# Cross-attention and FFN on one core: the prologue and the first batch in another order

## The chip, the core and the metric

The kernel runs on one core of one Trainium2 chip. The metric is device time in microseconds (us), as the median of several executions. The trace names the engines PE (TensorE; PEld is its weight load), DVE (VectorE), ACT (ScalarE), POOL (GpSimd) and SP (SyncE, which here issues all DMAs; SPq is its queue).

## What is computed

For 32 batches of 512 rows and 512 columns in f32: a layer norm of x, a cross-attention with one head over ctx, added to x; a second layer norm, and a linear FFN whose weight gets a low-rank addition, added again. Cut to what matters:

```
def xattn(query, key, value, Wq, bq, Wk, bk, Wv, bv):
    q = einsum('bnd,ed->bne', query, Wq) + bq
    k = einsum('bnd,ed->bne', key, Wk) + bk
    v = einsum('bnd,ed->bne', value, Wv) + bv
    attn = softmax(einsum('bqd,bkd->bqk', q, k), axis=-1)
    return einsum('bqk,bkd->bqd', attn, v)
def ffn(h, W, b, lora_down, lora_up, down_aux, up_aux):
    lilora = up_aux @ (lora_up @ (lora_down @ down_aux))
    return einsum('bsi,oi->bso', h, W) + b + einsum('bsi,oi->bso', h, lilora)
x = x + xattn(layernorm(x), ctx, ctx, Wq, bq, Wk, bk, Wv, bv)
x = x + ffn(layernorm(x), W, b, lora_down, lora_up, down_aux, up_aux)
```

## The kernel before

**Tiling.** P = 128 partitions, NT = 4 tiles of 128 rows or columns. Every operand of a matmul is split into a high and a low half (`_hi` in fp32r, `_lo` the rest), and `product` (L886) multiplies hi x hi, hi x lo and lo x hi for each of the four chunks: 12 matmuls of 128x512 into one PSUM bank. ScalarE makes the hi halves, VectorE or GpSimd the lo halves.

**Prologue.** M = Wq^T Wk is made once (L915 to L924): four chunks e of the raw weights, 12 matmuls each, into the four banks `bank_m`. The raw Wq and Wk lie in slots 1 and 2 of `x_sb`; their halves are borrowed from `gT` and `v`. VectorE makes the lo halves of Wq and, for e of 2 and 3, of Wk; GpSimd makes those of Wk for 0 and 1 (`lo_of_wk`, L505), after `rstd_of_x(0)`. TensorE then makes the rank-4 product of the LoRA weights (L933), transposes the normed x of batch 0 (`first_xnT`, L926, in `bank_s[2]` and `bank_s[3]` in turn, two of them before and two after the next), multiplies bk with Wq to u (L940) and makes the second LoRA product (L944). GpSimd and ScalarE make g's bias from Wk^T and bq (L570, L360). 12 small products (L912) run ahead of all that.

**A batch** (`step` on each engine). g(j) = M times the normed x, transposed (4 products); in the first batch then four products for the FFN weight (L1022); v(0); scores(0) to scores(3); v(1) to v(3); the FFN of the batch before; output(0) to output(3). g and v share the two banks `bank_gv`, so that g(2) waits for the lo half of g(0). Output(2) waits for x1(0) on VectorE, which empties its bank. Besides, VectorE takes each row's maximum of the scores, the statistics of the norms (`stats_of_x`, L630), `dot_of_x` (L641, x times u, which gives q times bk) and `turn` (L650), which transposes blocks of 32 in place; 16 DMAs (`move_blocks`, L244) then carry the blocks to their place. In the first and the last batch TensorE transposes instead (`first_pT`, L994).

**Order.** Each engine's list is written out by hand, and semaphores hold it. `every_batch` (L221) runs batch 0 (`first`), then a loop of 10 turns with three batches each, then batch 31 (`last`). In batch 0 the statistics, norms and turnings of batch 1's x stand behind v(1):

```
                if first:
                    first_lo_of_p(1)
                    for j in range(NT):
                        stats_of_next(j)
                    turn_next(0)
                    turn_next(1)
```

since x of batch 1 goes to slot 1 of `x_sb`, where the raw FFN weight (`wfT_raw`, L72) lies until it is split; SyncE waits for that (L283) and then loads x. GpSimd makes in this order: ctx's lo halves, q times bk, the additions of bv, rstd for batch 1, q times bk for batch 1, ctx's lo halves for batch 1, xnT's lo halves for batch 1, and rstd of x1 (L577 to L611).

## Time and profile before

| | us |
|---|---|
| median of 3 runs (1850.02 to 1850.15) | 1850.11 |
| the profiled execution's own time | 1853.33 |
| its span, first to last instruction | 1851.5 |
| TensorE busy (7820 matmuls) | 1804.5 |
| VectorE busy | 1188.7 |
| GpSimd busy | 965.7 |
| ScalarE busy | 745.3 |

The mean granted clock of TensorE is 0.99 of 2.4 GHz. A row of the timeline gives the start and the duration in us, the engine, the line, the operation and its operands; in brackets the idle time of the engine ahead of it and what ended it. Starts count from the first instruction. Instructions overlap at their ends, so the distance of two starts is what one costs in a row of them.

### The profile page before, as it was taken

How to read it: one execution, taken by the hardware profiler on the slowest of the kernel's cores; microseconds unless marked ns; L12 is line 12 of the kernel's file. 1: busy time of each engine (PE TensorE's matmuls, PEld its weight loads, DVE VectorE, ACT ScalarE, POOL GpSimd, SP SyncE). 2: the span in 40 equal slices, each digit the busy share in tenths (PEclk: the TensorE clock that was granted, in tenths of full speed). 3: DMA queues.
4: the chain of work that ended last, by engine and by line, in shares of the span. 5: the costliest groups of instructions: out<-in, count | busy, mean ns of one | idle time of the engine just before them, and what ended most of it. 6: DMA issues, size and time to landing. Idle time of an engine off the chain costs nothing.

```text
span 1851.5 us, 26182 instructions
## 1 busy us (share of the span) xinstructions
PE 1804.5 (97%) x7820; PEld 1466.9 (79%) x7820; DVE 1188.7 (64%) x2713; ACT 745.3 (40%) x1313; POOL 965.7 (52%) x1094
## 2 busy tenths in 40 slices
PE   7989999999999999999999999999999999999998
PEld 5667887887888788788878887887888788788887
DVE  4756666666666666666666666666666666666654
ACT  4333344433344433344433444433344433344431
POOL 2355555555556455556555555555556455556551
PEclk8989999999999999999999999999999999999999
DMA  5144454554454444454545454554454444454522
GB/s 188 56 104 119 117 129 81 117 121 114 118 127 93 108 121 118 115 128 89 114 117 118 119 129 83 115 120 114 119 129 92 106 120 118 114 124 94 114 51 67
DMA packets 843236, 205.53 MB, mean 111 GB/s; under 512 B 790795, under 2 KB 790795, under 8 KB 843169
## 3 DMA queue, kind: packets, MB, share of 16 engines
q1 hardware_dynamic: 843168, 204.90, 47.3%
q14 instruction: 58, 0.47, 0.1%
q8 instruction: 10, 0.16, 0.0%
HBM read 73.71 MB, written 33.55 MB: 58 GB/s over the span
## 4 chain that ended last, share of the span: by engine, by line
PE 86%; DVE 5%; SPq 4%; issue 3%; DMA 1%; ACT 1%; POOL 1%; DVEq 0%; POOLq 0%; ACTq 0%
PE bank_af L891 12%; PE bank_af L893 11%; PE bank_af L892 11%; PE bank_gv L891 11%; PE bank_gv L893 10%; PE bank_gv L892 10%; PE bank_s L893 6%; PE bank_s L892 6%; PE bank_s L891 6%; SPq L251 4%; DVE rows_blocks L651 1%; DVE stats L632 1%; DVE gT_lo L742 1%; DVE pT_lo L624 1%; DVE x_sb L724 1%
## 5 line engine op out<-in xcount | busy, mean ns | idle before, releaser
L374 ACT ACTIVATE row<-x_sb,offset,rstd 128x512 f32<-128x512 f32 x128 | 104.1, 814 | 368.0 <-POOL offset L551 368.0
L547 POOL TENSOR_TENSOR rstd<-var_eps,minus_half 128x1 f32<-128x1 f32 x128 | 70.2, 549 | 307.0 <-DVE var_eps L731 307.0
L891 PE MATMUL bank_gv<-xnT_hi,m_hi 128*128 128x512 f32 x512 | 206.0, 402 | 23.6 <-DVE gT_lo L742 18.2
L532 POOL TENSOR_TENSOR ctx_lo<-ctx_raw,ctx_hi 128x512 fp32r<-128x512 f32 x128 | 163.7, 1301 | 101.0 <-DVE pT_lo L624 79.3
L891 PE MATMUL bank_af<-v_hi,pT_hi 128*128 128x512 f32 x512 | 201.2, 393 | 6.3 <-DVE v_lo L624 4.1
L891 PE MATMUL bank_gv<-wv_hi,ctx_hi 128*128 128x512 f32 x512 | 202.2, 395 | 2.5
L651 DVE STREAM_TRANSPOSE rows_blocks<-row 128x512 f32<-128x512 f32 x248 | 174.8, 705 | 45.1 <-ACT row L374 38.0
L542 POOL TENSOR_TENSOR x1T_lo<-x1T_lo,x1T_hi 128x512 fp32r<-128x512 f32 x124 | 157.7, 1294 | 87.3 <-ACT x1T_hi L412 87.1
L892 PE MATMUL bank_gv<-xnT_lo,m_hi 128*128 128x512 f32 x512 | 202.2, 395 | 0.0
L893 PE MATMUL bank_gv<-xnT_hi,m_lo 128*128 128x512 f32 x512 | 202.2, 395 | 0.0
L891 PE MATMUL bank_af<-wf_hi,x1T_hi 128*128 128x512 f32 x512 | 200.0, 391 | 1.9 <-DVE x1T_lo L624 1.9
L892 PE MATMUL bank_af<-v_lo,pT_hi 128*128 128x512 f32 x512 | 200.3, 391 | 0.0
L893 PE MATMUL bank_af<-v_hi,pT_lo 128*128 128x512 f32 x512 | 200.2, 391 | 0.0
L892 PE MATMUL bank_af<-wf_lo,x1T_hi 128*128 128x512 f32 x512 | 199.9, 390 | 0.0
L893 PE MATMUL bank_af<-wf_hi,x1T_lo 128*128 128x512 f32 x512 | 199.9, 390 | 0.0
L893 PE MATMUL bank_gv<-wv_hi,ctx_lo 128*128 128x512 f32 x512 | 199.6, 390 | 0.0
L892 PE MATMUL bank_gv<-wv_lo,ctx_hi 128*128 128x512 f32 x512 | 199.3, 389 | 0.0
L891 PE MATMUL bank_s<-ctx_hi,gT_hi 128*128 128x512 f32 x512 | 199.3, 389 | 0.0
L893 PE MATMUL bank_s<-ctx_hi,gT_lo 128*128 128x512 f32 x512 | 199.2, 389 | 0.0
L892 PE MATMUL bank_s<-ctx_lo,gT_hi 128*128 128x512 f32 x512 | 199.2, 389 | 0.0
L383 ACT ACTIVATE gT_hi<-bank_gv,g_bias 128x512 fp32r<-128x512 f32 x128 | 88.2, 689 | 242.8 <-PE bank_gv L893 242.8
L752 DVE TENSOR_REDUCE minus_top<-bank_s 128x1 f32<-128x512 f32 x128 | 88.4, 691 | 140.2 <-PE bank_s L893 140.2
(118 smaller groups left out, 3687.8 us busy)
## 6 DMA issues: line engine op xcount, KB each, us to landing
x_sb<-in_x SPq DMA_DIRECT2D x128, 256.0 KB, 3.3
ctx_raw<-in_ctxT SPq DMA_DIRECT2D x32, 1024.0 KB, 7.1
out<-x_sb SPq DMA_DIRECT2D x128, 256.0 KB, 2.0
xnT_lo<-xn_blocks SPq DMA_DIRECT2D x496, 64.0 KB, 2.1
x1T_lo<-rows_blocks SPq DMA_DIRECT2D x496, 64.0 KB, 2.1
pT_lo<-rows_blocks SPq DMA_DIRECT2D x496, 64.0 KB, 2.1
x_sb<-in_wq SPq DMA_DIRECT2D x4, 256.0 KB, 5.5
x_sb<-in_wk SPq DMA_DIRECT2D x4, 256.0 KB, 6.2
```

The source lines that it names most:

```text
L251: sp.dma_start(to, blocks[a * Q:(a + 1) * Q, d, :, :, :].rearrange("p c j r -> p (c j) r")).then_inc(landed, DMA)
L374: act.activation(row[:, j % 2, :], x_sb[:, slot, j, :], ACT.Identity, bias=offset1[:, j:j + 1], scale=rstd1[:, j:j + 1]).then_inc(xn1_set, 1)
L383: act.activation(gT_hi[:, j, :], bank_gv[j % 2][:, :], ACT.Identity, bias=g_bias[:, j:j + 1]).then_inc(g_hi_set, 1)
L532: pool.tensor_tensor(ctx_lo[:, c, :], ctx_raw[:, c, :], full(ctx_hi[:, c, :]), ALU.subtract).then_inc(ctx_lo_set, 1)
L542: pool.tensor_tensor(x1T_lo[:, c, :], full(x1T_lo[:, c, :]), full(x1T_hi[:, c, :]), ALU.subtract).then_inc(x1T_lo_set, 1)
L547: pool.tensor_tensor(rstd1[:, j:j + 1], var_eps1[:, j:j + 1], minus_half[:, :], ALU.pow).then_inc(rstd1_set, 1)
L624: dve.tensor_tensor(lo, whole, full(hi), ALU.subtract).then_inc(done, 1)
L651: dve.transpose(blocks[:, :, :, j, :], source.rearrange("p (c d r) -> p d c r", d=NQ, r=Q)).then_inc(done, 1)
L752: dve.tensor_reduce(minus_top[:, j:j + 1], bank_s[j][:, :], AX_X, ALU.max, negate=True).then_inc(top_set, 1)
L891: pe.matmul(bank_[:, :], l_hi, r_hi, start=(c == 0), stop=False)
L892: pe.matmul(bank_[:, :], l_hi, r_lo, start=False, stop=False)
L893: last = pe.matmul(bank_[:, :], l_lo, r_hi, start=False, stop=(c == NT - 1))
```

## The change

It touches only what stands ahead of the loop. SyncE loads chunk 0 of the weights first, then two x tiles, chunk 1, two x tiles, and the rest; Wv goes ahead of ctx; x of batch 1 is loaded as soon as u is made, and the FFN weight goes to `rows_blocks` (where Wk^T lay) instead of slot 1. VectorE makes all lo halves of Wq and Wk, ahead of the statistics. TensorE transposes the normed x of batch 0 between the last matmuls of M, each tile in a bank of its own, and the LoRA products and u follow. VectorE multiplies x with u ahead of g's first lo half; statistics, norms and turnings of batch 1's x go ahead of the first maximum; the splitting of the FFN weight goes behind batch 1's `dot_of_x`, right ahead of the outputs. GpSimd makes q times bk ahead of ctx's lo halves, and batch 1's xnT ahead of batch 1's ctx. Line numbers below in rows of the order are those of each file.

```diff
-        wfT_raw, wvT_raw = wq_raw, wk_raw
+        wvT_raw = wk_raw
...
+        wfT_raw = wkT_raw
...
-            load_x(0, 0, 0)
-            load_x(0, 0, 1)
-            load_wqk(0)
-            load_x(0, 0, 2)
-            load_x(0, 0, 3)
-            for c in range(1, NT):
+            for c in range(NT):
                 load_wqk(c)
+                if c < 2:
+                    load_x(0, 0, 2 * c)
+                    load_x(0, 0, 2 * c + 1)
...
-            load_ctx(0)
             for e in range(NT):
                 sp.wait_ge(wqk_lo_set[e], 2)
             sp.dma_start(wvT_raw, wvT.rearrange("(c p) e -> p c e", p=P)).then_inc(wv_in, DMA)
+            load_ctx(0)
             sp.wait_ge(u_done, 1)
+            for j in range(NT):
+                load_x(1, 1, j)
+            sp.wait_ge(g_bias_set, NT)
             sp.dma_start(wfT_raw, wT.rearrange("(c p) e -> p c e", p=P)).then_inc(wf_in, DMA)
...
-                    if first:
-                        sp.wait_ge(wf_lo_set, NT)
-                    else:
+                    if not first:
 
                         sp.wait_ge(y_out, (b - 1) * NT * DMA + DMA)
                         sp.wait_ge(wv_lo_set, NT)
...
                 act.activation(m_hi[:, c, :], bank_m[c][:, :], ACT.Identity).then_inc(m_hi_set, 1)
+                act.wait_ge(first_xnT_done, c + 1)
+                act.activation(xnT_hi[:, :, tile(c)], spread(bank_s[c]), ACT.Identity).then_inc(xnT_hi_set, 1)
...
-            def first_hi_of_x(j):
-                act.wait_ge(first_xnT_done, j + 1)
-                act.activation(xnT_hi[:, :, tile(j)], spread(bank_s[2 + j % 2]), ACT.Identity
-                               ).then_inc(xnT_hi_set, 1)
-
-            first_hi_of_x(0)
-            first_hi_of_x(1)
-            act.wait_ge(t_done, 2)
-            act.activation(t2_sb, bank_s[0][0:UDIM, :], ACT.Identity).then_inc(t_set, 1)
-            first_hi_of_x(2)
-            first_hi_of_x(3)
-
...
+            act.wait_ge(t_done, 2)
+            act.activation(t2_sb, bank_s[0][0:UDIM, :], ACT.Identity).then_inc(t_set, 1)
             act.wait_ge(g_bias_set, NT)
...
-                if first:
-                    for c in range(NT):
-                        act.wait_ge(wf_sum, c + 1)
-                        act.activation(wf_hi[:, c, :], wfT_raw[:, c, :], ACT.Identity).then_inc(wf_hi_set, 1)
-                elif not last:
+                if not last:
                     for j in range(NT):
                         norm_of_x(b + 1, next_slot, j)
...
                     hi_of_x1(3)
+                else:
+                    for c in range(NT):
+                        act.wait_ge(wf_sum, c + 1)
+                        act.activation(wf_hi[:, c, :], wfT_raw[:, c, :], ACT.Identity).then_inc(wf_hi_set, 1)
                 probabilities(2)
...
                     first_hi_of_p(3)
-                    norm_of_x(b + 1, next_slot, 3)
+                    for c in range(NT):
+                        hi_of_xn(c)
...
             rstd_of_x(0)
-            lo_of_wk(0)
-            lo_of_wk(1)
...
                 if first:
-                    for c in range(NT):
-                        lo_of_ctx(b, c)
                     pool.wait_ge(g_bias_set, NT + 1)
                     q_dot_bk_of(b, slot)
+                    for c in range(NT):
+                        lo_of_ctx(b, c)
+                    rstd_of_x(b + 1)
                     pool.wait_ge(bias_in, 2 * DMA)
                     for j in range(NT):
                         add_bv(b, slot, j)
-                    rstd_of_x(b + 1)
...
                     q_dot_bk_of(b + 1, next_slot)
-                    if first:
-                        for c in range(NT):
-                            lo_of_ctx(b + 1, c)
                     for c in range(NT):
                         lo_of_xn(b + 1, c)
...
             for e in range(NT):
+                dve.wait_ge(wqk_hi_set, 2 * e + 1)
+                lo_of(wq_lo[:, e, :], wq_raw[:, e, :], wq_hi[:, e, :], wqk_lo_set[e])
+                dve.wait_ge(wqk_hi_set, 2 * e + 2)
+                lo_of(wk_lo[:, e, :], wk_raw[:, e, :], wk_hi[:, e, :], wqk_lo_set[e])
                 if e < 2:
                     stats_of_x(0, 0, 2 * e)
                     stats_of_x(0, 0, 2 * e + 1)
...
                 lo_of(m_lo[:, c, :], bank_m[c][:, :], m_hi[:, c, :], m_lo_set)
-            for j in range(NT):
-                dve.wait_ge(xnT_hi_set, j + 1)
-                lo_of(xnT_lo[:, :, tile(j)], spread(bank_s[2 + j % 2]), xnT_hi[:, :, tile(j)], xnT_lo_set)
-                if j == 1:
-                    dve.wait_ge(u_done, 1)
-                    dve.tensor_copy(u_rows[:, :], bank_s[1][:, :]).then_inc(u_set, 1)
-                    dve.tensor_reduce(sum_u[:, :], bank_s[1][:, :], AX_X, ALU.add).then_inc(u_set, 1)
+                dve.wait_ge(xnT_hi_set, c + 1)
+                lo_of(xnT_lo[:, :, tile(c)], spread(bank_s[c]), xnT_hi[:, :, tile(c)], xnT_lo_set)
+            dve.wait_ge(u_done, 1)
+            dve.tensor_copy(u_rows[:, :], bank_s[1][:, :]).then_inc(u_set, 1)
+            dve.tensor_reduce(sum_u[:, :], bank_s[1][:, :], AX_X, ALU.add).then_inc(u_set, 1)
...
                 if first:
+                    dve.wait_ge(u_set, 2)
+                    for j in range(NT):
+                        dot_of_x(b, slot, j)
                     dve.wait_ge(g_bias_set, NT)
...
                 lo_of_g(1)
+                if first:
+                    stats_of_next(0)
+                    stats_of_next(1)
+                stats_of_next(2)
+                stats_of_next(3)
                 lo_of_g(2)
                 lo_of_g(3)
                 if first:
                     wf_sums()
-                    lo_of_v(0)
-                    split_of_wf()
-                else:
-                    for j in range(NT):
-                        turn_next(j)
+                for j in range(NT):
+                    turn_next(j)
                 maximum(0)
...
                     first_lo_of_p(1)
-                    for j in range(NT):
-                        stats_of_next(j)
-                    turn_next(0)
-                    turn_next(1)
...
                     first_lo_of_p(3)
-                    turn_next(3)
                     for j in range(NT):
                         dot_of_next(j)
+                    split_of_wf()
...
                     if e == NT - 1:
                         last.then_inc(m_done, 1)
-
-            def first_xnT(j):
-                pe.wait_ge(xn_set, j + 1)
-                if j >= 2:
-                    pe.wait_ge(xnT_lo_set, j - 1)
-                transposes(bank_s[2 + j % 2], row[:, j, :], first_xnT_done)
+                        if c == 0:
+                            pe.wait_ge(ident_set, 2)
+                        first_xnT(c)
 
             pe.wait_ge(lora_in, 4 * DMA)
+            pe.wait_ge(xnT_lo_set, 1)
             pe.matmul(bank_s[0][0:RANK, :], ldT_sb[:, :], down_sb, start=True, stop=True).then_inc(t_done, 1)
...
             pe.matmul(bank_s[0][0:UDIM, :], luT_sb[:, :], t1_sb, start=True, stop=True).then_inc(t_done, 1)
-            first_xnT(2)
-            first_xnT(3)
...
-                        pe.wait_ge(m_lo_set, NT)
                         pe.wait_ge(xnT_lo_set, NT)
 
-                    def xn_chunk(c):
-                        pe.wait_ge(xnT_lo_set, count(b, c))
+                    def chunk(c):
+                        if first:
+                            pe.wait_ge(m_lo_set, c + 1)
+                        else:
+                            pe.wait_ge(xnT_lo_set, count(b, c))

```

**TensorE, end of M.** Before, the last two matmuls of M and what follows up to the first g (`bank_s<-ident,row` are transposes):

```order
L920 MATMUL bank_af<-v_hi,gT_lo 128x512
L921 MATMUL bank_af<-v_lo,gT_hi 128x512
L933 MATMUL bank_s<-u_rows,ldT_sb 4x512
L898 MATMUL bank_s<-ident,row 128x128 x8
L940 MATMUL bank_s<-x_sb,xn_blocks 128x512 x4
L944 MATMUL bank_s<-xn_blocks,luT_sb 50x512
L898 MATMUL bank_s<-ident,row 128x128 x8
L891 MATMUL bank_gv<-xnT_hi,m_hi 128x512
```

Now, from the last matmuls of M's second column on:

```order
L886 MATMUL bank_gv<-v_hi,gT_hi 128x512
L887 MATMUL bank_gv<-v_hi,gT_lo 128x512
L888 MATMUL bank_gv<-v_lo,gT_hi 128x512
L861 MATMUL bank_s<-ident,row 128x128 x4
L886 MATMUL bank_af<-v_hi,gT_hi 128x512
L887 MATMUL bank_af<-v_hi,gT_lo 128x512
L888 MATMUL bank_af<-v_lo,gT_hi 128x512
L861 MATMUL bank_s<-ident,row 128x128 x4
L886 MATMUL bank_af<-v_hi,gT_hi 128x512
L887 MATMUL bank_af<-v_hi,gT_lo 128x512
L888 MATMUL bank_af<-v_lo,gT_hi 128x512
L861 MATMUL bank_s<-ident,row 128x128 x4
```

Four transposes follow each column's last three matmuls; the three small products follow the last four, in a row up to the first g.

**VectorE, the end of batch 0, up to the first x1.** Before:

```order
L651 STREAM_TRANSPOSE xn_blocks<-row 128x16x32
L647 ISA row,dot_u<-x_sb,u_rows 128x512
L647 ISA dot_u 128x1
L647 ISA row,dot_u<-x_sb,u_rows 128x512
L647 ISA dot_u 128x1
L647 ISA row,dot_u<-x_sb,u_rows 128x512
L647 ISA dot_u 128x1
L647 ISA row,dot_u<-x_sb,u_rows 128x512
L647 ISA dot_u 128x1
L718 RECIPROCAL inv_sum<-row_sum 128x1 x4
L724 SCALAR_TENSOR_TENSOR x_sb<-bank_af,inv_sum,x_sb 128x512
```

Now:

```order
L599 TENSOR_TENSOR pT_lo<-bank_s,pT_hi 128x4x128
L622 ISA row,dot_u<-x_sb,u_rows 128x512
L622 ISA dot_u 128x1
L622 ISA row,dot_u<-x_sb,u_rows 128x512
L622 ISA dot_u 128x1
L622 ISA row,dot_u<-x_sb,u_rows 128x512
L622 ISA dot_u 128x1
L622 ISA row,dot_u<-x_sb,u_rows 128x512
L622 ISA dot_u 128x1
L599 TENSOR_TENSOR wf_lo<-rows_blocks,wf_hi 128x512 x4
L690 RECIPROCAL inv_sum<-row_sum 128x1 x4
L696 SCALAR_TENSOR_TENSOR x_sb<-bank_af,inv_sum,x_sb 128x512
```

The turning of batch 1's last row is gone from here, and the four `wf_lo` stand between the products with u (`dot_u`) and the first x1.

**GpSimd, batch 0 from the additions of bv on.** Before:

```order
L557 TENSOR_TENSOR x_sb<-x_sb,bv_rows 128x512 x4
L513 TENSOR_TENSOR rstd<-var_eps,minus_half 128x4
L516 TENSOR_TENSOR offset<-minus_mean,rstd 128x4
L520 TENSOR_TENSOR q_mean<-minus_mean,sum_u 128x4
L523 TENSOR_TENSOR q_centred<-q_mean,dot_u 128x4
L525 TENSOR_TENSOR q_scaled<-q_centred,rstd 128x4
L527 TENSOR_TENSOR q_dot_bk<-q_scaled,bqbk 128x4
L532 TENSOR_TENSOR ctx_lo<-ctx_raw,ctx_hi 128x512 x4
L537 TENSOR_TENSOR xnT_lo<-xnT_lo,xnT_hi 128x512 x4
```

Now:

```order
L494 TENSOR_TENSOR rstd<-var_eps,minus_half 128x4
L497 TENSOR_TENSOR offset<-minus_mean,rstd 128x4
L538 TENSOR_TENSOR x_sb<-x_sb,bv_rows 128x512 x4
L501 TENSOR_TENSOR q_mean<-minus_mean,sum_u 128x4
L504 TENSOR_TENSOR q_centred<-q_mean,dot_u 128x4
L506 TENSOR_TENSOR q_scaled<-q_centred,rstd 128x4
L508 TENSOR_TENSOR q_dot_bk<-q_scaled,bqbk 128x4
L518 TENSOR_TENSOR xnT_lo<-xnT_lo,xnT_hi 128x512 x4
L513 TENSOR_TENSOR ctx_lo<-ctx_raw,ctx_hi 128x512 x4
```

Batch 1's `ctx_lo` stand behind its `xnT_lo`; the additions of bv (`x_sb<-x_sb,bv_rows`), before ahead of batch 1's rstd, now follow it.

## Rows read from the trace of the kernel before

**Rows 1.** The page, the chain of work that ended last, by engine.
```profile
PE 86%; DVE 5%; SPq 4%; issue 3%; DMA 1%; ACT 1%; POOL 1%; DVEq 0%; POOLq 0%; ACTq 0%
```

**Rows 2.** Timeline of TensorE, the first matmul of M.
```profile
14.92 0.76 PE L919 MATMUL bank_gv<-v_hi,gT_hi 128*128 128x512 f32 x1 [8.52 <-POOL v_lo L507]
```

**Rows 3.** Timeline of TensorE in the loop, three of its waits.
```profile
783.47 0.50 PE L891 MATMUL bank_gv<-xnT_hi,m_hi 128*128 128x512 f32 x1 [0.91 <-DVE gT_lo L742]
...
950.03 0.50 PE L891 MATMUL bank_gv<-xnT_hi,m_hi 128*128 128x512 f32 x1 [0.91 <-DVE gT_lo L742]
...
953.65 0.50 PE L891 MATMUL bank_gv<-xnT_hi,m_hi 128*128 128x512 f32 x1 [0.60 <-DVE gT_lo L742]
```

**Rows 4.** Windows of TensorE: length, busy (matmuls), granted clock, DMA share, GB/s.
```profile
38.00:43.00 5.00, 5.00 (x13) 0.50 0.42 131
...
45.00:50.00 5.00, 5.00 (x23) 1.00 0.00 2
```

**Rows 5.** Timeline of TensorE, between M and the FFN weight's products.
```profile
28.30 1.02 PE L933 MATMUL bank_s<-u_rows,ldT_sb 100*4 100x512 f32 x2
...
29.25 1.09 PE L898 MATMUL bank_s<-ident,row 128*128 128x128 f32 x8
...
30.18 3.60 PE L940 MATMUL bank_s<-x_sb,xn_blocks 128*128 128x512 f32 x8
...
33.71 1.05 PE L944 MATMUL bank_s<-xn_blocks,luT_sb 4*50 4x512 f32 x2
...
37.45 0.77 PE L891 MATMUL bank_gv<-xnT_hi,m_hi 128*128 128x512 f32 x1 [1.66 <-DVE xnT_lo L624]
...
51.45 1.98 PE L1022 MATMUL bank_af<-xn_blocks 50*128 50x512 f32 x4
```

**Rows 6.** Timeline of ScalarE: first chunks of the weights, and v(1) of batch 0.
```profile
7.57 0.63 ACT L334 ACTIVATE gT_hi<-x_sb 128x512 fp32r<-128x512 f32 x1 [5.54 <-DMA x_sb<-in_wk]
...
10.19 0.63 ACT L334 ACTIVATE gT_hi<-x_sb 128x512 fp32r<-128x512 f32 x1 [1.47 <-DMA x_sb<-in_wk]
...
13.45 0.63 ACT L334 ACTIVATE gT_hi<-x_sb 128x512 fp32r<-128x512 f32 x1 [0.76 <-DMA x_sb<-in_wk]
...
72.73 0.60 ACT L388 ACTIVATE v_hi<-bank_gv 128x512 fp32r<-128x512 f32 x1 [1.41 <-PE bank_gv L893]
```

**Rows 7.** Timeline of VectorE, start.
```profile
8.23 0.69 DVE L624 TENSOR_TENSOR gT_lo<-x_sb,gT_hi 128x512 fp32r<-128x512 f32 x1 [2.24 <-ACT gT_hi L334]
...
8.84 0.69 DVE L632 BATCH_NORM_STATS2 stats<-x_sb 128x6 f32<-128x512 f32 x1
...
10.03 0.68 DVE L632 BATCH_NORM_STATS2 stats<-x_sb 128x6 f32<-128x512 f32 x1
```

**Rows 8.** Timeline of VectorE, batch 0 and the head of batch 1.
```profile
47.55 1.70 DVE L647 CUSTOM_DVE_ANT_0 row<-x_sb,u_rows 128x512 f32<-128x512 f32 x1
...
59.82 3.05 DVE L624 TENSOR_TENSOR wf_lo<-x_sb,wf_hi 128x512 fp32r<-128x512 f32 x4
...
73.97 0.68 DVE L624 TENSOR_TENSOR pT_lo<-bank_s,pT_hi 128x512 fp32r<-128x512 f32 x1
...
86.72 0.69 DVE L647 CUSTOM_DVE_ANT_0 row<-x_sb,u_rows 128x512 f32<-128x512 f32 x1
...
106.42 0.71 DVE L651 STREAM_TRANSPOSE rows_blocks<-row 128x512 f32<-128x512 f32 x1 [12.29 <-ACT row L374]
```

**Rows 9.** Timeline of GpSimd.
```profile
24.40 1.29 POOL L572 TENSOR_TENSOR b_rows<-b_rows,bv_rows 128x512 f32<-128x512 f32 x1
...
47.41 6.35 POOL L532 TENSOR_TENSOR ctx_lo<-ctx_raw,ctx_hi 128x512 fp32r<-128x512 f32 x4 [21.71 <-ACT ctx_hi L316]
...
99.80 4.96 POOL L537 TENSOR_TENSOR xnT_lo<-xnT_lo,xnT_hi 128x512 fp32r<-128x512 f32 x4 [4.09 <-ACT xnT_hi L416]
```

**Rows 10.** Timeline of SyncE's queue, moves of batch 1's turned x.
```profile
86.76 10.83 SPq L251 DMA_DIRECT2D xnT_lo<-xn_blocks  x16
```

**Rows 11.** Timeline of TensorE, outputs of batch 0 and third g of batch 1.
```profile
83.74 0.50 PE L891 MATMUL bank_af<-v_hi,pT_hi 128*128 128x512 f32 x1 [3.29 <-DVE v_lo L624]
...
113.06 0.79 PE L891 MATMUL bank_gv<-xnT_hi,m_hi 128*128 128x512 f32 x1 [4.39 <-DVE gT_lo L742]
```

More of the change, by code:

```diff
@@ L598, in step @@
                     q_dot_bk_of(b + 1, next_slot)
-                    if first:
-                        for c in range(NT):
-                            lo_of_ctx(b + 1, c)
                     for c in range(NT):
                         lo_of_xn(b + 1, c)
-                    if not first:
-                        lo_of_ctx(b + 1, 0)
-                        lo_of_ctx(b + 1, 1)
-                        pool.wait_ge(pT_lo_set, count(b, NT - 1))
-                        lo_of_ctx(b + 1, 2)
-                        lo_of_ctx(b + 1, 3)
+                    lo_of_ctx(b + 1, 0)
+                    lo_of_ctx(b + 1, 1)
+                    pool.wait_ge(pT_lo_set, count(b, NT - 1))
+                    lo_of_ctx(b + 1, 2)
+                    lo_of_ctx(b + 1, 3)
                 for j in range(NT):
@@ L801, in step @@
                 lo_of_g(1)
-                if not first:
-                    stats_of_next(2)
-                    stats_of_next(3)
-                else:
-                    dve.wait_ge(u_set, 2)
-                    dve.wait_ge(first_xnT_done, NT)
-                    for j in range(NT):
-                        dot_of_x(b, slot, j)
+                if first:
[3 more added lines that the diff above has]
+                stats_of_next(3)
                 lo_of_g(2)
@@ L813, in step @@
                     wf_sums()
-                    lo_of_v(0)
-                    split_of_wf()
-                else:
-                    for j in range(NT):
-                        turn_next(j)
+                for j in range(NT):
+                    turn_next(j)
                 maximum(0)
-                if not first:
-                    lo_of_v(0)
+                lo_of_v(0)
                 maximum(1)
@@ L836, in step @@
                     first_lo_of_p(1)
-                    for j in range(NT):
-                        stats_of_next(j)
-                    turn_next(0)
-                    turn_next(1)
                 else:
@@ L913, in _, with first_xnT @@
             last.then_inc(warmed, 1)
+            def first_xnT(j):
+                pe.wait_ge(xn_set, j + 1)
+                transposes(bank_s[j], row[:, j, :], first_xnT_done)
             for e in range(NT):
@@ L957, in g @@
                     elif j == 0:
-                        pe.wait_ge(m_lo_set, NT)
                         pe.wait_ge(xnT_lo_set, NT)
-                    def xn_chunk(c):
-                        pe.wait_ge(xnT_lo_set, count(b, c))
+                    def chunk(c):
[3 more added lines that the diff above has]
+                            pe.wait_ge(xnT_lo_set, count(b, c))
                     product(bank_gv[j % 2], lambda c: (m_hi[:, c, tile(j)], m_lo[:, c, tile(j)]),
-                            lambda c: (xnT_hi[:, c, :], xnT_lo[:, c, :]), g_done,
-                            xn_chunk if j == 0 and not first else None)
+                            lambda c: (xnT_hi[:, c, :], xnT_lo[:, c, :]), g_done, chunk if j == 0 else None)
                 def v(j):
```

24 lines of the change are left out of this document (4 added, 20 removed).

## The prediction

> **What bounds the kernel now.** I read the chain of work that ended last first: TensorE holds 86% of it [rows 1], so the end moves only with TensorE's own work and its idle time. Its waits in the first 130 us come next, in its timeline: the longest is 8.5 us, up to the first matmul of M at 14.9 [rows 2]; then 3.29 us before the outputs of batch 0 and 4.39 before the third product g of batch 1 [rows 11]. In the loop there is little to win: where TensorE waits there, it is 0.91 and 0.60 us, once in three batches, 166.6 us apart [rows 3]. So all is decided before 113 us, where the loop's rhythm begins, and what is gained up to there is carried unchanged to the end.
>
> Two prices come from windows of TensorE. At its upper level, 2.4 GHz (granted 1.00), 22 steps of a 128x512 matmul fill 5 us: 0.227 us each. At the lower, 1.2 GHz (granted 0.50), a step costs 0.2 us more [rows 4]. The 48 matmuls of the first four g start at 37.45 after 1.66 us of idle and end at 51.45, where the next row begins [rows 5]: 14.0 us, where 48 x 0.227 = 10.9 would do. **A cold start costs 3.1 us.**
>
> **Part one: from the start to the first g.** The weight chunks move to the head of SyncE's queue, the x tiles behind them. Before, the 4th tile of 256 KB let ScalarE start at 7.57 us, the 8th at 10.19, the 12th at 13.45 [rows 6]. Chunk e=0 is now 1st and 2nd; I take 4.8 us, and nothing later hangs on it. Chunk e=1 is 5th and 6th: between 7.57 and 10.19 I take the middle, 8.9; these rows are its bounds, 1.3 us either way. Chunks 2 and 3 keep their places.
> ScalarE needs 1.1 us for two hi halves; VectorE 0.61 for a lo half (8.23 to 8.84) and 1.19 for the statistics of one tile (8.84 to 10.03) [rows 7]. GpSimd's two wk_lo go to VectorE. So M(e=0) runs from 6.7 to 9.4. The statistics of x1, the 4th tile, end by 9.1 and the lo halves of e=1 at 10.7: M(e=1) runs from 10.75 to 13.5. Two more statistics, 2.4 us, and two lo halves, 1.3, and M(e=2) starts at 14.45; chunk 3 is split by 15.7, ahead of its turn. Before, 8.5 us of waiting ended at 14.9 with nothing of M done. **From 14.45 on I find nothing that TensorE waits for until the outputs.** The sum: 24 matmuls of e=2 and 3, 5.5 us; 16 transposes, now between M's columns, 2.0 (eight took 0.93 us, from 29.25 to 30.18, and I add a little for the changes between kinds); the rank-4 product 0.95, u 3.5, the up product 1.0 [rows 5]: together to 27.35. There g starts, against 37.45: **-10.1 us**, and at the upper level, since no idle time precedes it: **-3.1**.
> By the rate of the Trainium skill (DMA: Bandwidth & Descriptors, Anatomy of one DMA: some 2 us fixed, then 436 bytes a ns) chunk e=1 would be there at 6.4 us, M(e=1) would start 0.7 us sooner, behind VectorE, and the total would be 1824.2; the rows, with a 4th tile at 7.57, speak for the slower landing.
> Edits with one answer: GpSimd's last product for g's bias is through at 25.7 [rows 9] and the sums on ScalarE, now ahead of the second LoRA product, just before that product ends at 27.35. ctx, sent some 5.6 us later, has 17 us until ScalarE splits it at 33.6. The x loads of batch 1 are sent at 26.4 and needed at 34.7, the FFN weight behind them at 40.8. The four products of x with u, now between u and lo_of_g(0) on VectorE, end at 30.6, and the first g's hi half at 30.8. If this cover went, the third g would wait; it has 1.1 us. They cost 1.70 us each before, beside GpSimd's ctx_lo at 1.59 each [rows 8, 9], and 0.73 where GpSimd stands, as now, with ctx_lo put behind them.
>
> **Part two: inside batch 0.** Statistics, norm and turning of batch 1's x now stand before the first maximum. The statistics run from 34.7 to 39.4, the sums for the FFN weight follow its last product at 41.9 and end at 42.7, four turnings at 0.7 end at 45.6; scores(0) needs VectorE at 47.4. Before, the last turning ended at 86.7, and only there began the 16 block moves, 10.8 us of SyncE's queue [rows 10]. They now go out from 45.7 to 56.5 and are wanted at 67. Batch 0's own products keep their order: from g's start to TensorE's first idle time at 80.45 (83.74 less 3.29) [rows 11] stand 43.0 us; six matmuls of output(0), 1.4, and the cold start, 3.1, are in it. So v(3) ends at 27.35 + 38.5 = 65.9.
>
> **Part three: outputs, and the head of batch 1.** From the end of a v to the end of VectorE's two lo halves pass 1.9 us (72.7 to 74.6) [rows 6, 8]: 67.9. Then, all ahead of the first x1, come four products with u, 2.9 (70.8), and four wf_lo, moved here. Alone they cost 2.5; in the rows they took 3.05, partly beside GpSimd's additions [rows 8]. GpSimd starts xnT_lo at 71.9, so two of them share the time with it; for both sides I take the contended prices of rows 8 and 9, 1.65: VectorE is through at 75.3. Bounds: 73.3 without contention, 77.4 if all four pay. x1(0) is out at 76.4. TensorE has done output(0) and (1) at 71.4 and waits **5.1 us**, a wait that the change makes: output(2) starts cold at 76.5. Up to the next dependence stand 48 matmuls (two outputs, two g): 14.0, so 90.5.
> The other way goes over GpSimd: from 71.9 two xnT_lo at 1.65 and two at 1.24, then four ctx_lo of batch 1, 5.0, which stood ahead of them before: 82.7. Before, xnT_lo ended at 104.76, the first x1 row was turned at 106.42 and the third g started at 113.06 [rows 9, 8, 11]. The same steps, 1.66 and 6.64, now give **91.0**, the later of both ways. TensorE's idle time there shrinks from 4.39 us to 0.5, so no cold start: another **-3.1**.
>
> **Sum.** 113.06 to 91.0 is -22.1 us, with the 3.1 behind it -25.2. The profiled execution took 1853.3 us (span 1851.5), so 1828.1; it stands 3.2 above the median of 1850.1, and against that the forecast is **1824.9 us**. The loop's code is as before. A measurement of this kernel tells 0.2%, 3.7 us, from no change.
>
> **The rivals.**
> A, the forecast: chance 0.50, from 1822.9 to 1826.5 by the bounds of wf_lo (-0.7 and +1.5) and of the landing (1.3, half of it covered by VectorE).
> B: the clock falls in one of M's two new gaps (9.4 to 10.75, 13.5 to 14.45). For it: 1.66 us of idle, with thin products before it, did it at 37.45 [rows 5]. Against: 0.91 us in the loop does not [rows 3]. It would hold for 12 or 13 of M's matmuls on the path: +2.5, 1827.4. Chance 0.20. The Trainium skill (TensorE: Matmul & The Clock Gate, A second HAM failure mode: psum-queue depth-cycling) tells of short idles between groups of matmuls that make the clock swing between its levels; by that rule B would be likelier than A.
> C: the idle time before batch 1's third g is 2 us rather than 0.5 (x1(0) early, GpSimd late) and the clock falls there after all. The last -3.1 stays away: 1828.0. Chance 0.12.
> D: a cover that I cost at nothing is gone: ScalarE, with norms, wf_hi and probabilities in one queue, or VectorE, whose list between 27 and 46 us has no hole, holds TensorE for 2 to 8 us: 1827 to 1833. Chance 0.11.
> E, slower than before: the loop enters another rhythm. TensorE idles there 0.91 and 0.60 us in one batch of three [rows 3]. If the new phase made each of the 31 later batches pay 1 us more, that would be +31: 1856. It decides from 0.8 us a batch on. Against it: the code of the loop and its waits are the same, and the idle times come back at equal distance and size. Chance 0.03.
> F: the change doesn't do what it says: ctx_lo of batch 1 behind xnT_lo on GpSimd, and wf_lo ahead of x1, give the early turning back, and with losses in M batch 1's third g comes at 109 or later: 1847 to 1850. It would take 18 us more than I count. Chance 0.04.
>
> **How the numbers follow.** Likeliest is A, 1824.9. The range reaches over B, C and both together (1830.5): 1822.5 to 1830.5 leaves out E, F, a part of D and the edges of A, less than 2 in 10. Faster by over 0.2%: A to D and a part of F, 0.95; within: 0.02, the rest of F; slower: E, 0.03.
>
> **What would show it.** In the profile after: M's first matmul before 8 us; the first g at 27 to 28 with no idle ahead of it and granted 1.00; the moves for batch 1's xnT over before 60; TensorE's longest wait, 4 to 6 us, before output(2), for VectorE's x1 behind wf_lo; batch 1's third g near 91 with less than 1 us of idle; the loop's 166.6 us for three batches unchanged. Wrong would be a first g after 30 us, a wait inside batch 0 before the outputs, or a third g of batch 1 after 95.

## The result: 20 us less, at the upper edge of the range

The changed kernel takes **1829.86 us** (median of 4 runs, 1828.76 to 1832.73) against 1850.07 of the kernel before (4 runs, 1847.71 to 1850.15): ratio **0.9898 [0.9883, 0.9913]**, faster by 1.0%. The two medians alone give a ratio of 0.9891. The forecast was 1824.9 with a range of 1822.5 to 1830.5. The median of 1829.86 lies 0.6 below the upper end of that range; the measured ratio of 0.9898 times 1850.1 is 1831.2, 0.7 above it. By the ratio's interval the change saves 16 to 22 us, where the forecast said 25. The profiled execution took 1829.72 us (span 1827.9). On the page, the engines and the chain that ended last [rows 1]:

```profile
PE 1793.7 (98%) x7820; PEld 1460.0 (80%) x7820; DVE 1184.1 (65%) x2715; ACT 744.8 (41%) x1313; POOL 962.5 (53%) x1092
```
```profile
PE 80%; DVE 4%; issue 2%; SPq 1%; DMA 0%; DVEq 0%; ACT 0%
```

TensorE's 7820 matmuls now keep it busy for 1793.7 us, where they took 1804.5: the same instructions, fewer of them at the lower clock (the mean granted clock is 0.998, it was 0.99).

**Up to the first g**, TensorE and, below it, ScalarE's first hi half of each weight chunk [rows 2, 5, 6]:

```profile
10.67 0.47 PE L886 MATMUL bank_gv<-v_hi,gT_hi 128*128 128x512 f32 x1 [1.13 <-DVE v_lo L599]
...
14.23 0.47 PE L886 MATMUL bank_gv<-v_hi,gT_hi 128*128 128x512 f32 x1 [0.59 <-ACT v_hi L335]
...
21.16 0.60 PE L861 MATMUL bank_s<-ident,row 128*128 128x128 f32 x4
...
26.27 1.06 PE L906 MATMUL bank_s<-xn_blocks,luT_sb 4*50 4x512 f32 x2
...
27.26 0.50 PE L854 MATMUL bank_gv<-xnT_hi,m_hi 128*128 128x512 f32 x1
```
```profile
4.43 0.63 ACT L334 ACTIVATE gT_hi<-x_sb 128x512 fp32r<-128x512 f32 x1 [2.41 <-DMA x_sb<-in_wk]
...
8.56 0.63 ACT L334 ACTIVATE gT_hi<-x_sb 128x512 fp32r<-128x512 f32 x1 [2.98 <-DMA x_sb<-in_wk]
```

The row of g has no bracket: nothing is waited for. The first g stands at 27.26 (forecast 27.35), and M's two gaps are 1.13 and 0.59 us (forecast 1.35 and 0.95).

**Windows of TensorE** (length, busy, granted clock, DMA share, GB/s), the starts of M and g, the whole of batch 0, the outputs, the third g [rows 4]:

```profile
5.00:15.00 10.00, 8.28 (x35) 1.00 1.00 331
...
27.30:71.40 44.10, 44.10 (x193) 1.00 0.45 132
...
70.00:80.00 10.00, 7.30 (x26) 0.83 0.00 0
...
90.00:100.00 10.00, 8.52 (x30) 0.83 0.34 60
```

From 27.3 to 71.4 TensorE has no hole and the upper clock throughout. A mean of 0.83 over 10 us is 1.7 us lost to the lower level (0.17 of 10 us); it stands there twice, behind the two waits that are left [rows 11]:

```profile
74.16 0.50 PE L854 MATMUL bank_af<-v_hi,pT_hi 128*128 128x512 f32 x1 [2.70 <-DVE x_sb L696]
...
91.48 0.52 PE L854 MATMUL bank_gv<-xnT_hi,m_hi 128*128 128x512 f32 x1 [4.56 <-DVE gT_lo L714]
```

What leads to them, on VectorE and on GpSimd [rows 8, 9]:

```profile
70.71 2.49 DVE L599 TENSOR_TENSOR wf_lo<-rows_blocks,wf_hi 128x512 fp32r<-128x512 f32 x4
...
73.37 0.73 DVE L696 SCALAR_TENSOR_TENSOR x_sb<-bank_af,inv_sum,x_sb 128x512 f32<-128x512 f32 x1
...
84.84 0.71 DVE L626 STREAM_TRANSPOSE rows_blocks<-row 128x512 f32<-128x512 f32 x1 [7.44 <-ACT row L365]
...
90.72 0.71 DVE L714 SCALAR_TENSOR_TENSOR gT_lo<-bank_gv,g_bias,gT_hi 128x512 fp32r<-128x512 f32 x1
```
```profile
70.87 0.58 POOL L501 TENSOR_TENSOR q_mean<-minus_mean,sum_u 128x4 f32<-128x4 f32 x1 [24.71 <-DVE dot_u L622]
71.53 0.53 POOL L504 TENSOR_TENSOR q_centred<-q_mean,dot_u 128x4 f32<-128x4 f32 x1
...
73.22 4.98 POOL L518 TENSOR_TENSOR xnT_lo<-xnT_lo,xnT_hi 128x512 fp32r<-128x512 f32 x4
78.15 5.02 POOL L513 TENSOR_TENSOR ctx_lo<-ctx_raw,ctx_hi 128x512 fp32r<-128x512 f32 x4
83.13 0.56 POOL L528 TENSOR_TENSOR rstd<-var_eps,minus_half 128x1 f32<-128x1 f32 x1
```

The second fence is one chain without a hole: products with u, q times bk, xnT_lo, ctx_lo, rstd of x1, and from there ScalarE's row and VectorE's turn at 84.84. VectorE then works with pauses of 0.16 us only up to `gT_lo` at 90.72, which the third g waits for; it starts at 91.48, 6.64 us behind the turn. The loop keeps its rhythm: idle times of 0.95 and 0.61 us at 261.18 and 264.80, and again 166.6 us later [rows 3].

### The profile page after: what moved, and what is told of

It reads as the page before. It is cut to its first block, busy times and chain, and to the rows that moved or that the text cites. A ratio compares the mean times of both kernels' runs of the same rounds, so it can differ in the third digit from the quotient of the medians.

```text
span 1827.9 us, 26182 instructions
## 1 busy us (share of the span) xinstructions
PE 1793.7 (98%) x7820; PEld 1460.0 (80%) x7820; DVE 1184.1 (65%) x2715; ACT 744.8 (41%) x1313; POOL 962.5 (53%) x1092
## 4 chain that ended last, share of the span: by engine, by line
PE 80%; DVE 4%; issue 2%; SPq 1%; DMA 0%; DVEq 0%; ACT 0%
PE bank_af L854 11%; PE bank_af L856 11%; PE bank_af L855 11%; PE bank_gv L854 10%; PE bank_gv L856 10%; PE bank_gv L855 10%; PE bank_s L856 6%; PE bank_s L854 6%; PE bank_s L855 6%; DVE rows_blocks L626 1%; DVE gT_lo L714 1%; DVE stats L607 1%; SPq L252 1%; DVE x_sb L696 0%; DVE stats L699 0%
```

## The experiments

The question is why 5 us of the forecast are missing, and what holds batch 1's third g. Theory S: the profiled execution of before had cold starts that its median does not have, so a gain against it may not be counted in full against the median. Rival R: a profiled execution is longer by a fixed amount. For the rest: the third g hangs on GpSimd's chain, not on the outputs.

**The kernel before, once more.** No edit.

> The kernel before, unchanged, for its spread. Theory S (the spread is the clock): the executions of this kernel lie between 1847.5 and 1853.5 us, and what sets one apart from the other is how long TensorE stays at the lower level behind its idle times at 37, 84, 101, 112 us and in the tail; the third g of batch 1 starts at 110 to 113.1 us and moves with the total. Rival R (a fixed cost of the profile): the profiled execution stands 3.2 us above the others whatever its clock does, and the third g is at 113.06 again.

Measured: 1848.57 us (1847.79 to 1850.77, 11 runs), ratio 0.9996 [0.9987, 1.0005]. Its profiled execution, and the same window of both executions of the one kernel, this one first and that of [rows 4, 5] second:

```profile
37.55 0.47 PE L891 MATMUL bank_gv<-xnT_hi,m_hi 128*128 128x512 f32 x1 [1.66 <-DVE xnT_lo L624]
...
110.27 0.80 PE L891 MATMUL bank_gv<-xnT_hi,m_hi 128*128 128x512 f32 x1 [4.55 <-DVE gT_lo L742]
```
```profile
36.80:43.60 6.80, 6.04 (x27) 1.00 0.48 158
```
```profile
36.80:43.60 6.80, 6.15 (x15) 0.50 0.50 168
```

The same idle time of 1.66 us, and 27 matmuls in the window instead of 15: here the clock stayed at 2.4 GHz, there it was at 1.2. The third g comes 2.8 us sooner, the span is 3.5 shorter (1848.0 to 1851.5), and from the third g to the end both take the same (1737.7 and 1738.4). S holds for this pair. R as a fixed amount doesn't: this profiled execution took 1850.34, 1.8 above the median of its runs, and those of the changed kernel and of the ten runs below lie between 2.8 below and 1.0 above theirs. The 49 further executions of the kernel before go the way of S, though the two groups overlap: the 26 with a mean granted clock of 0.993 or 0.994 have a median of 1848.1 us, the 23 with 0.990 to 0.992 one of 1850.3; the execution of the rows had 0.990 and took 1853.3.

**The changed kernel, once more.** No edit.

> The changed kernel, unchanged, for its spread. Theory S: it has two stretches at the lower level where the kernel before has six, so it spreads less, 1828.5 to 1831 us, third g of batch 1 at 91.5. Rival R: profiled execution 3 us above the others.

Measured: 1831.01 (1829.81 to 1831.15, 4 runs), ratio 0.9898 [0.9882, 0.9913].

```profile
73.49 0.50 PE L854 MATMUL bank_af<-v_hi,pT_hi 128*128 128x512 f32 x1 [2.69 <-DVE x_sb L696]
...
90.85 0.80 PE L854 MATMUL bank_gv<-xnT_hi,m_hi 128*128 128x512 f32 x1 [6.14 <-DVE gT_lo L714]
```
```profile
70.00:80.00 10.00, 7.31 (x32) 1.00 0.00 0
...
90.00:100.00 10.00, 9.15 (x29) 0.69 0.38 67
...
1808.00:1828.00 20.00, 15.48 (x68) 0.91 0.14 52
```

Output(2) starts warm this time, at a granted 1.00 behind the same 2.7 us of idle, so TensorE is done sooner and waits 6.14 us instead of 4.56: the third g still comes 17.4 us behind the start of output(2), as before (17.3). Something else sets it. Behind the third g the clock now stays low for longer (0.69 over 10 us, where it was 0.83), and it falls behind the tail's idle time of 1.94 us, where the first profiled execution kept 1.00:

```profile
1807.00:1827.00 20.00, 15.81 (x77) 1.00 0.14 52
```

**The prologue alone.** The kernel before with the loads, M, transposes and LoRA products of the change, without x of batch 1 early.

```diff
-            load_x(0, 0, 0)
-            load_x(0, 0, 1)
-            load_wqk(0)
...
+                        first_xnT(c)
```

> The prologue's part alone (weights first, all lo halves of the weights on VectorE, transposes inside M, Wv ahead of ctx); batch 1's statistics, norms and turnings, the FFN weight and the x loads stay as in the kernel before. Theory: the parts add up. First g at 27.3 us with no cold start, so 10.2 + 3.1 = 13.3 us less at the end of v(3), and batch 1's third g at 99 to 100: 1836 to 1838 us. Rival: the two parts share their gain, since the late turning of x is waited for anyway (SyncE loads x only behind the split FFN weight): the third g stays at 105 or later, 1842 us or more.

Measured: 1839.07 (1838.42 to 1841.24, 5 runs), ratio 0.9945 [0.9931, 0.9959]: -10.4 us against the kernel before on the same chip (1849.46), where the theory of 1836 to 1838 had counted 3.1 us for a cold start on top of the earlier g. The first g starts at 26.57 and the third at 99.31, after 4.43 us of idle. Against the warm execution of the kernel before (37.55 and 110.27) both come 11.0 us earlier: the whole gain is the earlier start.

**Batch 1's x early alone.** The prologue of before; loads, FFN weight and the order inside batch 0 of the change.

```diff
-        wfT_raw, wvT_raw = wq_raw, wk_raw
+        wvT_raw = wk_raw
...
+        wfT_raw = wkT_raw
...
+            for j in range(NT):
+                load_x(1, 1, j)
```

> The other part alone: x of batch 1 loaded and turned early, FFN weight in rows_blocks and split ahead of the outputs, GpSimd's new order; prologue as in the kernel before. Theory: first g at 37.4, cold, v(3) ends at 79, and from there 25.8 us to the third g of batch 1 as in the changed kernel (65.7 to 91.5): 104.8, so 8.3 less, 1841 to 1843 us. Rival: shared gain, then this part alone gives 12 us or more, 1838 or less.

Measured: 1838.69 (1837.98 to 1839.25, 5 runs), ratio 0.9941 [0.9927, 0.9954], -10.8 us, 2.5 more than expected: the first g also came earlier, at 36.08 (warm, after 1.67 us of idle), and the third at 100.30. The parts sum to -21.2; both together (the changed kernel once more, against the same 1849.46) give -18.5; each ratio is known to some 2.6 us, so the 2.7 between the two is not clear of noise. Neither part is a passenger.

**Six small matmuls ahead of the first g.** The kernel before, with its 1.66 us of idle filled.

```diff
             first_xnT(3)
+            pe.wait_ge(t_set, 2)
+            pe.wait_ge(m_hi_set, NT)
+            for c in range(6):
+                pe.matmul(bank_s[0][:, :], m_hi[:, 0, 0:P], m_hi[:, 0, :], start=True, stop=True)
```

> The kernel before, with six matmuls of 128x512 whose result nobody reads put into TensorE's 1.66 us of idle time ahead of the first g, behind the second LoRA product's copy. Theory S: the cold start there (3.1 us) comes in some executions of the kernel before and not in others; with the filler it comes in none, so the first g starts at 37.5 to 37.7 at granted 1.00 and the median falls to the lower edge of the kernel before, 1847.4 to 1848.5, with executions above 1850.5 gone. Rival: the clock's fall there is set by the small products ahead, not by the idle time; then the spread stays 1847.5 to 1852.5.

Measured: 1849.13 (1846.98 to 1850.82, 11 runs), ratio 1.0001 [0.9992, 1.001]. The idle time is down to 0.28 us, and neither the median nor the spread has moved: a miss. Against the median, the cold start at the first g is worth nothing that can be measured (the interval leaves room for 1.5 us, not for 3.1); the spread must come from the other waits too. In this run's profiled execution the first g is warm, and the clock falls at the outputs, from 80 to 90 us:

```profile
80.00:90.00 10.00, 9.09 (x26) 0.66 0.31 53
```

In the two profiled executions above, it is 0.73 there in one and 0.83 in the other.

**The FFN weight split in a hole.** The changed kernel, VectorE's wf_lo moved ahead of the lo half of v(1).

```diff
+                else:
+                    split_of_wf()
                 lo_of_v(1)
...
-                    split_of_wf()
```

> The changed kernel, with the four wf_lo put where VectorE waits anyway (57.4 to 60.3 us, ahead of lo_of_v(1)) instead of ahead of the first x1. Theory: batch 1's third g hangs on GpSimd's chain (q_dot, xnT_lo, ctx_lo, then rstd of x1), so TensorE's 2.7 us ahead of output(2) go to 0.3 or less and come back ahead of the third g, which starts at 90.4 to 91.5 as before: 1829 to 1831 us, no gain over the changed kernel but for what the clock gives (1.5 us at most). Rival: the wait for x1 is on the path: 2.7 us less, 1827.5.

Measured: 1829.92 (1828.01 to 1830.88, 4 runs), ratio 0.9895 [0.988, 0.991]: the time of the changed kernel.

```profile
71.37 0.50 PE L855 MATMUL bank_af<-v_hi,pT_hi 128*128 128x512 f32 x1 [0.29 <-DVE x_sb L696]
...
89.81 0.79 PE L855 MATMUL bank_gv<-xnT_hi,m_hi 128*128 128x512 f32 x1 [7.27 <-DVE gT_lo L714]
```
```profile
70.49 0.20 POOL L501 TENSOR_TENSOR q_mean<-minus_mean,sum_u 128x4 f32<-128x4 f32 x1 [24.71 <-DVE dot_u L622]
```

The wait before output(2) is all but gone, and TensorE stands longer before the third g instead: 7.27 us, where the two executions of the changed kernel have 4.56 and 6.14. The third g itself moved by 1.7 us only, and by GpSimd: without wf_lo beside them its small operations take 0.20 us, not 0.52 to 0.58, and xnT_lo starts at 71.48 instead of 73.22 (1.4 us of it by these operations, 0.4 because the whole execution is that much ahead).

**rstd of x1 ahead of ctx_lo.** The changed kernel, GpSimd's order in batch 0.

```diff
+                    if first:
+                        for j in range(NT):
+                            rstd_of_x1(b, j)
                     lo_of_ctx(b + 1, 0)
...
-                for j in range(NT):
-                    rstd_of_x1(b, j)
+                if not first:
+                    for j in range(NT):
+                        rstd_of_x1(b, j)
```

> The changed kernel, with GpSimd's rstd of x1 of batch 0 put ahead of batch 1's ctx_lo. Theory: the four ctx_lo, 5.0 us, leave the path of the third g; the x1 rows are turned from 79.9 instead of 84.8 and the third g is then set by TensorE itself or VectorE, at 86.9 to 87.5: 4 us less, and with an idle time under 1 us no cold start either, 1.7 to 3.1: 1823 to 1827 us. Rival: ctx_lo, now later, holds v(0) of batch 1 and gives it back: 1829 or more.

Measured: 1832.24 (1831.97 to 1833.23, 4 runs), ratio 0.991 [0.9895, 0.9925]: not faster than the changed kernel, against the expectation.

```profile
89.95 0.50 PE L858 MATMUL bank_gv<-xnT_hi,m_hi 128*128 128x512 f32 x1 [0.98 <-DVE gT_lo L718]
...
130.94 0.50 PE L858 MATMUL bank_af<-v_hi,pT_hi 128*128 128x512 f32 x1 [3.95 <-DVE x_sb L654]
```

The third g's wait is gone as expected; what is left is 0.98 us before another g. But 3.95 us and a cold start came in at batch 1's output(0): given back later. The explanation, which this run alone doesn't show: ctx_lo ends at 90.2 now, and SyncE's queue, which waits for it before it loads the next ctx, sends the moves of x1T, xnT and pT behind it.

**No wait up to batch 1.** The two edits before, and the products with u and xn's hi halves in batch 0 where the loop has them, ahead of v(2)'s halves.

```diff
...
-                else:
-                    for j in range(NT):
-                        dot_of_next(j)
+                for j in range(NT):
+                    dot_of_next(j)
                 lo_of_v(2)
...
```

> Both together, and batch 1's products with u and the hi halves of its xnT one place earlier (behind the lo halves of v(1) and p(1)), so that GpSimd has xnT_lo done before the outputs. Theory: v(3) ends at 65.8, outputs and two g run without a wait, 16.4 us, and the third g starts at 82.3 to 83 as in the loop, at the upper level: 8.5 to 9 us less at the third g and 1.7 to 3 for the cold starts: 1818.5 to 1821.5 us. Rival: VectorE's products with u beside GpSimd, or a late lo half of v(2), hold the outputs; third g at 86 or later, 1824 or more.

Measured: **1826.04** (1823.24 to 1827.62, 4 runs), ratio 0.988 [0.9865, 0.9895], some 5 us above the expectation. q times bk is made at 63.9, xnT_lo ends at 69.9, and TensorE waits for nothing from 14 to 115 us. Then again:

```profile
124.91 0.79 PE L854 MATMUL bank_af<-v_hi,pT_hi 128*128 128x512 f32 x1 [3.95 <-DVE x_sb L652]
```
```profile
84.38 0.38 SPq L242 DMA_DIRECT2D ctx_raw<-in_ctxT  x1
84.89 12.81 SPq L252 DMA_DIRECT2D x1T_lo<-rows_blocks  x16
97.81 11.02 SPq L252 DMA_DIRECT2D xnT_lo<-xn_blocks  x16
108.87 10.71 SPq L252 DMA_DIRECT2D pT_lo<-rows_blocks  x16
```

SyncE's queue is one chain from 84.38 on; the last row of x1 was turned at 81.2.

**The old order of loads.** The changed kernel, x ahead of the weights.

```diff
-            for c in range(NT):
+            load_x(0, 0, 0)
+            load_x(0, 0, 1)
+            load_wqk(0)
+            load_x(0, 0, 2)
+            load_x(0, 0, 3)
+            for c in range(1, NT):
                 load_wqk(c)
-                if c < 2:
-                    load_x(0, 0, 2 * c)
-                    load_x(0, 0, 2 * c + 1)
```

> The changed kernel with one thing put back: the x tiles of batch 0 ahead of the weight chunks in SyncE's queue, in their old order. Theory: the early head of the first chunk is what lets M and the statistics run side by side. With the old order the first chunk lands at 7.57 us (the changed kernel: 4.43), M begins some 2.5 to 3 us later, its later columns wait for lo halves behind VectorE's statistics, and the first g comes at 29.0 to 30.5 instead of 27.26; the time is 1 to 3 us above the changed kernel's. Rival: the gain of the prologue is the sixteen transposes put between M's columns and the small products behind them alone, and TensorE catches up before the first g: first g within 0.3 us of 27.26, time the same.

Measured: 1834.06 (1833.31 to 1835.63, 5 runs), ratio 0.9918 [0.9905, 0.9932], some 3 to 4 us above the changed kernel.

```profile
9.14 0.77 PE L888 MATMUL bank_gv<-v_hi,gT_hi 128*128 128x512 f32 x1 [3.56 <-DVE v_lo L601]
...
30.15 0.50 PE L856 MATMUL bank_gv<-xnT_hi,m_hi 128*128 128x512 f32 x1
```

M starts at 9.14 instead of 6.54 and cold, and the first g comes 2.9 us later; the third g at 94.40 carries the same 2.9. The place is the expected one, the way isn't: behind its first matmul M waits for nothing, so the two gaps of the changed kernel are gone, and the cold start stands in their place. The order of the loads is worth some 3 of the 10 us. The other 7.3 (37.45 to 30.15) can be split by these rows: M starts 5.8 us earlier than in the kernel before (14.92 [rows 2], where it waited for GpSimd's lo halves of Wk, now VectorE's), and from M's start to the first g stand 21.0 us instead of 22.5, cold in both. So it is the lo halves on VectorE first, and the new place of the transposes for 1.5 us, about the idle time that is gone. No run changes only one of the two.

**ctx_lo between the rstd.** The kernel of "no wait up to batch 1" with each ctx_lo in a hole of GpSimd's. The diff is against that kernel.

```diff
-                    if first:
-                        for j in range(NT):
+                    for j in range(NT):
+                        if first:
                             rstd_of_x1(b, j)
-                    lo_of_ctx(b + 1, 0)
-                    lo_of_ctx(b + 1, 1)
-                    pool.wait_ge(pT_lo_set, count(b, NT - 1))
-                    lo_of_ctx(b + 1, 2)
-                    lo_of_ctx(b + 1, 3)
+                        if j == 2:
+                            pool.wait_ge(pT_lo_set, count(b, NT - 1))
+                        lo_of_ctx(b + 1, j)
```

> The kernel of e6 with GpSimd's four ctx_lo of batch 1 set one by one between the four rstd of x1 instead of behind them. Theory: in e6 the 3.95 us before output(0) of batch 1 stem from SyncE's queue, which stands at the load of ctx until ctx_lo(3) is through at 84.38 us and so sends the moves of x1T, xnT and pT each some 3.4 us late. Each ctx_lo takes 1.25 us and fits a hole of 1.9 us between two rstd, so the last is through at about 80.6, the moves of x1T start at 81.3 to 81.6 behind VectorE's last turning of x1, the third g stays at 82.3 without a wait, and the wait before output(0) of batch 1 falls from 3.95 to under 1 us with no cold start behind it: 1820 to 1823 us. Rival: GpSimd's ctx_lo in the holes delay an rstd and with it x1, the third g is late by what is won, or the wait before output(0) of batch 1 has another cause (the norm of x on ScalarE): then it stays at 3 us or more and the time at 1825 to 1827.

Measured: **1819.56** (1819.36 to 1821.28, 5 runs), ratio 0.9843 [0.9829, 0.9856]: the fastest version, some 10 us below the changed kernel.

```profile
79.01 1.30 POOL L511 TENSOR_TENSOR ctx_lo<-ctx_raw,ctx_hi 128x512 fp32r<-128x512 f32 x1
```
```profile
80.33 0.38 SPq L242 DMA_DIRECT2D ctx_raw<-in_ctxT  x1
80.99 12.26 SPq L252 DMA_DIRECT2D x1T_lo<-rows_blocks  x16
```
```profile
120.74 0.50 PE L852 MATMUL bank_af<-v_hi,pT_hi 128*128 128x512 f32 x1 [0.70 <-DVE x_sb L650]
```

The moves start 3.9 us earlier, the wait before output(0) falls from 3.95 to 0.70, and TensorE runs at a granted 1.00 from 5 to 140 us. So SyncE's queue held output(0) of batch 1.

**GpSimd's order untouched, the rest early.** The changed kernel with only the products with u, the FFN weight's lo halves and xn's hi halves moved.

```diff
-                elif not last:
+                if not last:
                     for c in range(NT):
                         hi_of_xn(c)
...
+                else:
+                    split_of_wf()
                 lo_of_v(1)
...
-                else:
-                    for j in range(NT):
-                        dot_of_next(j)
+                for j in range(NT):
+                    dot_of_next(j)
...
-                    for j in range(NT):
-                        dot_of_next(j)
-                    split_of_wf()
```

> The changed kernel with GpSimd's order untouched (xnT_lo, ctx_lo, then the rstd of x1); only the products with u and the hi and lo halves of the FFN weight and of xn stand earlier on VectorE and ScalarE. Theory: the path to the third g is GpSimd's chain and starts with q_dot, 7 us earlier here (63.9 instead of 70.9): xnT_lo to 69.9, ctx_lo to 74.9, rstd, and 8.3 us later the third g, 83.5 to 84.5 us, after 1 to 2 us of idle; SyncE's queue is free at 75, so nothing waits before output(0) of batch 1: 1820 to 1824 us. Rival: only the outputs' x1 counts (VectorE's wait), not GpSimd's chain: third g at 82.3 with no idle; or what is won is lost again before output(0) of batch 1 as in e6, 1825 to 1828.

Measured: **1821.88** (1820.57 to 1825.63, 4 runs), ratio 0.9858 [0.9843, 0.9873].

```profile
83.41 0.50 PE L850 MATMUL bank_gv<-xnT_hi,m_hi 128*128 128x512 f32 x1 [1.46 <-DVE gT_lo L712]
...
87.56 0.50 PE L850 MATMUL bank_gv<-xnT_hi,m_hi 128*128 128x512 f32 x1 [1.10 <-DVE gT_lo L712]
```

With GpSimd's chain 6.8 us earlier (64.06 instead of 70.87) and in the same order, the third g comes 8.1 us earlier (the 1.4 us of q times bk beside wf_lo are gone too), and from its first rstd of x1 (75.06) to the third g stand 8.35 us, as in the changed kernel (83.13 to 91.48); the clock stays at 1.00. So the chain set it. What the changed kernel leaves on the table is the start of this chain, behind v(3)'s halves.

## Why the prediction was right, and where it failed

**Right: up to the first g.** -10.2 us against -10.1 (26.59 instead of 27.26 in the second profiled execution, so executions differ there by more than the forecast missed), from the same steps: e=1 was split at 8.56 (taken 8.9), u and the LoRA products as in the rows of before. By the rate that the Trainium skill gives for one DMA issued from GpSimd (DMA: Bandwidth & Descriptors, Anatomy of one DMA) the estimate for this landing was 6.4; these loads are issued by SyncE, many in a row, and the row decides against the estimate. The prologue alone has the first g at 26.57; with the old order of loads it comes at 30.15. Rival B, a fall of the clock inside M, didn't happen in either profiled execution of the changed kernel (a granted 1.00 from M's start to the first g); the rule of the Trainium skill (TensorE: Matmul & The Clock Gate, A second HAM failure mode: psum-queue depth-cycling), by which it would have been likelier, is not borne out by gaps of 1.13 and 0.59 us.

**Right: inside batch 0.** No wait from 27.3 to 71.4; the 16 moves ran from 46.51 to 58.2 (forecast 45.7 to 56.5). Of rival D nothing came.

**Right in its place, wrong in its size: the wait before output(2).** VectorE's wf_lo behind the products with u does make TensorE wait, but 2.70 us and not 5.1. The step put contended prices of 1.65 us on two of the wf_lo. All four took 2.49 us together. So x1(0) came 2.3 us earlier than forecast. What slowed down was the other side: GpSimd's four operations of 128x4 took 0.52 to 0.58 us each beside wf_lo, and 0.20 with wf_lo elsewhere. They cost GpSimd's chain 1.4 us, and kept xnT_lo from meeting wf_lo at all. By the Trainium skill (GPSIMD Engine Reference, 1. Specifications) GpSimd's interfaces to SBUF are shared with VectorE, with contention where VectorE has two SBUF inputs, as wf_lo has; the trace agrees, with 0.20 against 0.53.

**Right: the third g at 91.48** (forecast 91.0), through GpSimd's chain: xnT_lo to 78.15, ctx_lo to 83.13 (forecast 82.7), and 8.35 us more (forecast 8.30). That it is met to 0.5 us is partly luck: xnT_lo started 1.3 us later than forecast (73.22 for 71.9), and then took 4.9 us where 5.8 had been put for contention with wf_lo, which didn't come.

**Failed: the last -3.1, "so no cold start".** The step took TensorE's own way to be nearly as long as GpSimd's (90.5 against 91.0). With the shorter wait before output(2), and 48 matmuls behind it in 12.8 us where 14.0 had been taken, TensorE was done at 86.9 and waited 4.56 us, and the clock fell. That is rival C in its cause and more than twice its idle time. Of the 3.1 only 2.0 came: from the third g to the end, 1738.4 us before and 1736.4 now. Most of that is luck, too. In the profiled execution of before the tail's 1.94 us of idle was followed by the lower clock, in that of after it was not: from there to the end stand 16.9 us before and 15.3 now, 1.6 of the 2.0. In the second pair of profiled executions, where the tail is cold in both, the third g is 1737.7 us from the end before and 1737.8 now, so nothing of the 3.1 is left.

**Failed: "it stands 3.2 above the median, and against that the forecast is".** This is the larger part. Subtracting 3.2 from both sides takes the offset for a constant of profiling. It was not: the changed kernel's profiled execution stands 0.14 below its own median, and a second profiled execution of before shows the offset's place: with the first g warm instead of cold, the third comes 2.8 us sooner, and the change gains 18.8 us up to the third g against it, not 21.6. The sum had counted that cold start as a gain of its own (-3.1) and then took it off again with the offset. The miss adds up: 3.2 for the offset, 0.14 for the one that came in its place, 0.5 for the third g and 1.1 for the cold start behind it make 4.9, and 1824.9 and 4.9 are the 1829.86 measured, but for rounding. So the range, built of mechanisms against one execution, ended at 1830.5, while the measured ratio of 0.9898 times 1850.1 is 1831.2. That the first g is warm in the execution that sets the median was not seen directly; the filler, which took its idle time away and gained nothing, speaks for it, and so does the prologue alone, whose 10.4 us are the earlier start without a cold start on top.

**Also mis-sized: "a cold start costs 3.1 us".** It is 3.1 in [rows 5], but 1.7 at both waits of the changed kernel's first profiled execution, and nothing and 3.1 at the same two waits of its second. So the price is no constant: the same wait can be followed by a loss of nothing or of up to 3.1 us.

What stays open: how often each idle time is followed by the lower clock, and so how the spread of the kernel before is made up.

## What to carry to other kernels

Before you take a gain against a profiled execution over to the median, look at the granted clock behind each short idle time: if it fell there, ask whether it falls in the median execution, and count that part once. A wait on the bound engine that is removed goes to the next dependence as long as the chain of another engine sets that one; follow the chain back to its first instruction (here four products with u) and move that. A forecast that adds two steps and meets the row may still have both of them wrong, as with xnT_lo here. When you reorder a helper engine, list what a DMA queue holds behind each of its results: ctx_lo was needed by nobody soon, but SyncE stood at it with 48 moves behind.
